# A two-layer graph network on one core: where VectorE adds a block's sum in the third pass

**Profile.** One profiled execution on the slowest core, in us unless ns is written; L12 is line 12 of the kernel. 1 busy time (PEld: TensorE's weight loads), 2 busy tenths in 40 slices (PEclk: granted clock), 3 DMA queues, 4 the chain that ended last, 5 costly groups with the idle time before them and its releaser, 6 DMA issues.

```text
span 1543.5 us, 35073 instructions
## 1 busy us (share of the span) xinstructions
PE 1312.6 (85%) x13033; PEld 1205.6 (78%) x13033; DVE 1159.4 (75%) x2458; ACT 1199.4 (78%) x1397; POOL 1058.1 (69%) x1015
## 2 busy tenths in 40 slices
PE   0488888888888898789989899679999999999993
PEld 0387778787887888677767787579999999999993
DVE  7899999999999998622545433467887888888885
ACT  6588888888898897767878788567777687777873
POOL 4647757777676862677777777367777777777771
PEclk9899999999999999899999999899999999999997
DMA  6343444444444433675556565678878787887872
GB/s 180 87 142 132 150 146 144 135 145 147 143 143 147 141 96 99 171 221 147 163 154 175 173 178 164 203 204 237 240 234 217 223 254 217 233 250 238 242 217 63
DMA packets 191400, 269.87 MB, mean 175 GB/s; under 512 B 29416, under 2 KB 149896, under 8 KB 191224
## 3 DMA queue, kind: packets, MB, share of 16 engines
q1 hardware_dynamic: 163576, 210.86, 43.3%
q0 software_dynamic: 27648, 56.68, 14.5%
HBM read 190.99 MB, written 76.44 MB: 173 GB/s over the span
## 4 chain that ended last, share of the span: by engine, by line
POOL 24%; DVE 23%; PE 21%; issue 17%; ACT 7%; DMA 4%; DVEq 3%; SPq 0%; ACTq 0%; POOLq 0%
POOL rows_all L1009 23%; PE banks L1395 20%; DVE region_b L1874 3%; DVE dst_hot L1874 2%; ACT near_wide L1327 2%; DMA rows_all<-table,src_all 2%; ACT near L1294 2%; DVE src_hot L1874 2%; DVE src_in_all L1874 1%; DVEq L1951 1%; DVE region_b L1906 1%; DVEq L2394 1%; DVE hot L1874 1%; POOL region_b L1026 1%; DVE from_hot_end L1874 1%
## 5 line engine op out<-in xcount | busy, mean ns | idle before, releaser
L1009 POOL DMA_INDIRECT rows_all<-table,src_all x864 | 1004.3, 1162 | 381.4 <-issue 272.7
L1294 ACT ACTIVATE near<-banks 128x1024 fp32r<-128x1024 f32 (+2 forms) x288 | 236.2, 855 | 78.0 <-PE banks L1395 76.1
L1327 ACT ACTIVATE near_wide<-near_in 128x1024 fp32r<-128x1024 uint8 (+1 forms) x288 | 238.5, 886 | 70.7 <-PE banks L1395 63.2
L1395 PE MATMUL banks<-near,htab 128*128 128x256 f32 x1764 | 279.6, 298 | 0.0
L1395 PE MATMUL banks<-near_wide,htab 128*128 128x512 f32 x882 | 232.2, 414 | 13.6 <-ACT near_wide L1327 13.5
L1359 ACT ACTIVATE dst_wide<-dst_slots 128x1792 fp32r<-128x1792 bf16 (+1 forms) x120 | 190.4, 1587 | 59.1 <-DMA dst_slots<-dst_tab 33.7
L1395 PEld LDWEIGHTS banks<-near,htab 128*128 128x128 f32 x1764 | 231.5, 193 | 3.5
L1299 ACT ACTIVATE near_bytes<-near 128x1792 uint8<-128x1792 f32 (+1 forms) x144 | 229.2, 1591 | 4.6
L1395 PE MATMUL banks<-hot,rows_all 128*128 128x128 f32 x1728 | 216.2, 279 | 14.6 <-DMA rows_all<-table,src_all 14.6
L1395 PEld LDWEIGHTS banks<-hot,rows_all 128*128 128x128 f32 x1728 | 208.5, 196 | 18.9 <-issue 12.1
L1395 PEld LDWEIGHTS banks<-near_wide,htab 128*128 128x128 f32 x882 | 163.8, 195 | 60.1 <-ACT near_wide L1327 24.1
(11 more groups left out here) (236 smaller groups left out, 1967.3 us busy)
## 6 DMA issues: line engine op xcount, KB each, us to landing
near_in<-near_tab SPq DMA_DIRECT2D x108, 192.0 KB, 2.6
near_tab<-near_bytes SPq DMA_DIRECT2D x72, 224.0 KB
rows_all<-table,src_all POOLq DMA_INDIRECT x864
near_tab<-near_bytes SPq DMA_DIRECT2D x72, 192.0 KB
src_in_all<-src_tab SPq DMA_DIRECT2D x60, 224.0 KB
region_b<-type_tab SPq DMA_DIRECT2D x60, 224.0 KB
dst_slots<-dst_tab SPq DMA_DIRECT2D x30, 448.0 KB
src_in_all<-src_tab SPq DMA_DIRECT2D x60, 192.0 KB
```

The costliest lines, as they stand in the source:

```text
L1009: nc.gpsimd.indirect_dma_start(out=to[:, c, :], out_offset=None, in_=tab[layer], in_offset=bass.IndirectOffsetOnAxis(ap=cols[:, c:c + 1], ...
L1294: nc.scalar.activation(near[slot][:, at:at + own, :], near_ps[h][:, 0:own, :], ACT.Copy)\
L1327: nc.scalar.activation(wide_piece(n, h), near_slot(n)[:, :, at:at + size, :].rearrange("p b j f -> p j b f"), ACT.Copy).then_inc(near_wide ...
L1395: return nc.tensor.matmul(to, left, right, start=start, stop=stop)
```

**Starting point.**

| what | value |
|---|---|
| time, median of 3 runs | 1546.18 us (1541.65 to 1551.52) |
| span of the profiled execution | 1543.5 us |
| busy, whole span | PE 85%, DVE 75%, ACT 78%, POOL 69% |
| 1050 to 1450 us, within the third pass: PE busy in each 100 us | 98.07, 94.81, 97.97, 98.21 us |
| the same: DVE busy | 79.88, 80.85, 83.69, 82.71 us |
| the same: gathers of GpSimd | 286, 292.0 us busy, and 82.8 us of issue time between them |
| `agg` adds of VectorE, 1030 to 1500 us | 14 of 128x256 (blocks), 42 of 128x128 (groups) |

**Computes.**

```python
h = jnp.maximum(_layernorm(x, axis=-1), 0.0)
m_in = jnp.concatenate([h[src], edge_emb_W[edge_type]], axis=-1)
m = relu(m_in @ msg_W.T + msg_b)
agg = segment_sum(m, dst, num_segments=N)
agg = agg / clip(deg, 1.0)[:, None]
out = agg @ upd_W.T + upd_b
x = x + layernorm(h + out) * ln_g + ln_b
```

**Modification.** In the third pass `block_add` of the block before moves from the start of the block's second step to its first step, behind `message_rests_of` and `source_hot` of that step. It thus stands ahead of that step's `group_hot`, `types_hot_of`, `group_rows` and `group_add`. The count that `group_add` waits for follows: from the first step on it includes the block before.

```diff
                         elif layer == 2:
-                            if u == 1 and not first:
-                                block_add(b - 1, groups_before(at - 1))
                             if at > 0:
                                 message_rests_of(at - 1)
                             if at + 1 < LAST[2]:
                                 source_hot(at + 1)
+                            if u == 0 and not first:
+                                block_add(b - 1, groups_before(at - 1))
                         if hot_next is not None:
                             group_hot(hot_next)
...
                         else:
-                            blocks = OFF[layer] + (b if u > add_at else max(b - 1, 0))
+                            blocks = OFF[layer] + (b if u > add_at or layer == 2 else max(b - 1, 0))
```

**Estimate beforehand.** The prediction took TensorE as the bound, with no work removed: 6 us off its wait for the add, 3 us back in new stalls for `message_rest`, so 3 us faster, 1543 us, range 1535 to 1552 us.

**Effect.** Run time went up by 0.95%.

The changed kernel takes 1563.47 us (median of 7 runs, 1555.62 to 1566.66) against 1546.18 us (median of 7, 1541.65 to 1551.69) before: the ratio is 1.0095, 95% interval 1.0073 to 1.0116 (the two medians alone would give 1.011). It is slower by about 1%. The profiled execution spans 1564.8 us, 21.3 us more than that of before.

What follows compares the result with a forecast made beforehand.

Steps and rivals of the forecast that it cites:

- What bounds the stretch: Third pass, where the change acts: TensorE is the bound, busy 98.21 of 100 us, VectorE 82.71; GpSimd's gathers run close behind.
- The gain: Block ends: TensorE's wait for the add ahead of the next block's first sums goes, 6 us at most over the pass.
- The slip behind the wait: Block ends: VectorE waits for TensorE, group work slips 0.8 to 0.9 us, `message_rest` stalls 0.5 us at half, 3 us back.
- The strongest way to the other side: VectorE loses its lead at every block end; TensorE waits about 1 us more each, 14 us less 6 gained: 1554 us.

**Why the prediction was wrong.**

**The main cause.** VectorE, in the block's first step, waits until TensorE has closed the old block's sum, and only then loads the register for the add; the group's one-hot and rows and `message_rest` are chained behind it. TensorE waits for the end of that chain at every one of the 14 block ends: its waits for `message_rest` are 27.8 us in the third pass where they were 4.5 us, and its clock falls to the lower of its two levels after some of these stalls. The wait alone, without moving the add, took 1557.49 us (ratio 1.0063); the changed kernel with only the register load put ahead of the wait took 1547.53 us (ratio 0.9998, 0.9979 to 1.0017), where the full change took 1563.47 us. It takes both: the wait holds VectorE, and the bare load lengthens the chain behind it.

**What bounds the stretch: right.** TensorE was the bound, at 98.21 busy us of 100, and it was its idle time that grew; GpSimd followed.

**The gain: the wait fell as forecast, but it was no gain.** The prediction took off at most 6 us of TensorE's wait for the add. It fell by 7.0 us over the pass. But at a block end where VectorE is behind, TensorE then only comes to its next wait, for `message_rest`, earlier by as much, as below.

**The slip behind the wait: the mechanism was right, its size was the step that failed.** The prediction let the add start 0.05 us after TensorE's last matmul, from 1213.2 us, and gave a new stall of 0.5 us at about half of the ends, 3 us in all. Measured, 23.3 us came back, and the clock took some 6 us more. Four things make up the 23.3 us:

- *The register load.* The add starts 0.85 us after TensorE's end, not 0.05, at 13 of the 14 ends (1.20 us at the other). At the one block end that the prediction read, the load of the add's column number was hidden, as VectorE was busy while it ran. Behind a wait it is bare. This could be read in the trace before: at four of its 14 block ends, at 1048.11 us for one, the add had waited for TensorE and came 0.85 us behind it. With the load ahead of the wait the gap was 0.13 us, so the load and its register steps cost 0.72 us at each end, 10 us at 14. The same shows without the add: where VectorE only waited, its next instruction came 0.04 us after TensorE's.
- *TensorE asks earlier.* The prediction took 1215.91 us as the moment at which TensorE wants `message_rest`, 2.76 us after it closed the old sum. That moment held a stall of 0.28 us for the add (the line stands below this list), which the change takes away. In the changed kernel it is 2.48 us. With the chain on VectorE at 4.06 us instead of the predicted 3.21 us, this block end comes out: 0.45 us, which the prediction rounded to 0.5, and 0.85 and 0.28 us give the 1.58 us measured.
- *All fourteen ends, not half.* The groups stand some 2.7 steps apart, three to a block of eight steps, so they hit the same places in each block: each block's first step had the group's one-hot and rows for the next step. This could be read from the spacing (44 groups, not some 43, in 118 steps) and was guessed instead. With the groups one step earlier the changed kernel took 1548.85 us (ratio 1.0006).
- *More work in some chains.* At nine of the 14 ends small statistics operations of early output units also stood between the group's rows and `message_rest`; there the stall was 1.86 to 2.23 us instead of 1.57 to 1.58.

TensorE's stall for the add at this block end, in the trace of the kernel before:

```profile
1215.00 1.06 PE L1395 MATMUL banks<-dst_wide,message_top 128*128 128x256 f32 x7 [0.28 <-DVE agg L2402]
```

**The clock: not in the prediction.** Stalls of about 2 us did more than their own length. After the changed kernel's stall of 2.20 us at 1292 to 1294 us the granted clock fell. Its windows and TensorE's timeline there:

```profile
1290.00:1295.00 5.00, 2.62 (x27) 2.27 (x25) 4.45 (x12) 3.38 (x4) 3.78 (x5) 0.97 0.62 162
1295.00:1300.00 5.00, 5.00 (x46) 4.99 (x45) 3.58 (x7) 2.89 (x3) 1.09 (x2) 0.69 0.69 187
```

```profile
1294.31 1.58 PE L1395 MATMUL banks<-dst_wide,message_rest 128*128 128x256 f32 x7 [2.20 <-DVE message_rest L2456]
...
1295.68 3.10 PE L1395 MATMUL banks<-hot,rows_all 128*128 128x128 f32 x16
```

With a granted clock of 0.69 in that window, a mix of 2.4 and 1.2 GHz, the group's 16 matmuls took 3.10 us where the same ones took 1.95 us in the kernel before, and the seven of `message_rest` 1.58 instead of 1.10: 1.6 us lost behind one stall. From 1050 to 1500 us the changed kernel has five such dips, the kernel before one, behind its stall of 2.06 us. The five make the groups' matmuls 6.3 us longer, the one of before 1.0 us; a longer dip at the opening of the pass, before the first block end, adds 1.1 us. That is 6.4 of the 7.0 us by which the groups' matmuls grew. With the register load ahead of the wait the longest stall at a block end was 1.53 us and there was no dip, and with the group's one-hot ahead of it the longest was 1.78 us and again there was none. So 0.7 us less at each end brought back more than its 10 us. That the shorter stalls are why the dips went is a reading of the traces and not shown: no run held the stalls and changed the clock alone, and the length of a stall does not settle it. With the wait alone a dip followed a stall of 1.78 us, and in the changed kernel with the groups one step earlier one followed a stall of 1.72 us. The Trainium skill, "TensorE: Matmul & The Clock Gate", section "HAM oscillation — how this bites in real kernels", describes a kernel whose waits of some 3 to 5 us let TensorE go cold, so that it works on at half rate behind them. This case's trace agrees that the cost lies behind the wait, with 3.10 us for 1.95 us of work, but here it came behind a wait of 2.20 us, and the measurement decides.

**The strongest way to the other side** was named rightly: VectorE loses its lead at every block end. It was priced at 1 us each, 1554 us in all; the trace shows 1.57 to 2.23 us each. Slower by over 1% was given 5% and within 1% was given 91%. The measured 0.95% (0.73 to 1.16) lies at the edge between them, and that it falls within 1% bears out no step of the sum, which forecast a gain.

**What to carry to other kernels.**

When an instruction moves up in an in-order queue, the wait it carries moves too: work out the moment at which that wait ends from the other engine's timeline, and count everything that is queued behind it up to the next hand-over, the register loads above all. A load whose value is known early belongs ahead of the wait; placed behind it, it was the difference between 1547.53 and 1563.47 us here. (Whether it would also make the kernel before faster, where at least four adds pay it bare, was not run.) When a wait is taken off an engine, ask what that engine waits for next: it comes there earlier, and the gain can go into that wait. Where two kinds of work are interleaved by a fixed spacing, count how their places fall together before taking an average: three groups to eight steps fell on every block end.

**What the runs showed of the hardware that was not expected.**

- A wait of VectorE for TensorE ends 0.03 to 0.04 us after the last matmul's modelled end when an ordinary instruction follows, and 0.13 to 0.14 us when the add on a loaded register follows, but 0.85 us when the register load stands between. The load's own record is 309 ns and its register steps 190 and 23 ns; the rest of the 0.72 us is not shown. The Trainium skill, "DMA: Bandwidth & Descriptors", section "Latency and other measured facts", gives about 600 ns as the floor of `tensor_load`. The record here is shorter, 309 ns, and the measurement decides for it; the cost with its register steps, 0.72 us, lies above it.
- Not every long stall was followed by a dip of the clock: in the changed kernel those of 2.23 us ending at 1330.30 us, 2.21 us at 1401.73 us, 1.86 us at 1436.06 us and 2.21 us at 1507.97 us were not, and one of 1.86 us at 1365.51 us was. In the kernel before the longest stall of this stretch, 2.51 us ending at 1227.72 us, was not, and that of 2.06 us ending at 1181.19 us was.
